# Inverse norms of the second stage: one power on GpSimd in place of a chain on VectorE

## The edit

The inverse norms move from VectorE to GpSimd, where a maximum and one power with an exponent of -0.5 stand in place of twelve operations. The exponent is a tile filled once. GpSimd now waits for the sums of squares, and in slots with t = 0 for the variances. VectorE keeps the moments of the layer norm and the product of mean and inverse deviation, for which it now waits for GpSimd.

```diff
-RN_STEPS = 1 + RSQRT_STEPS
+RN_STEPS = 2
...
-    nt = sb("nt", [P, 2, 2 * HEADS + NT])
+    minus_half = sb("minus_half", [P, 2 * HEADS + NT])
...
             def inverse_norms(i, t):
 
-                lo, hi = 0 if live(i) else 2 * HEADS, 2 * HEADS
-                if live(i):
-                    dve.wait_ge(ssqd, 2 * (NT * i + t) + 2)
                 if live(i - 2) and t == 0:
                     moments(i - 2)
-                    hi += NT
-                s = ssq[:, t % 2, lo:hi]
-                steps = [lambda: dve.tensor_scalar(s, s, 1e-24, None, ALU.max)]
-                steps += rsqrt_steps(dve, s, rn[:, t, lo:hi], nt[:, 0, lo:hi], nt[:, 1, lo:hi])
-                assert len(steps) == RN_STEPS
-
-                before = NT * i + t if live(i) else TILES * DEPTH + i - BATCHES
-                for k, make in enumerate(steps):
-                    make().then_inc(newt, 1)
-                    dve.wait_ge(newt, RN_STEPS * before + k + 1)
-                if hi > 2 * HEADS:
-                    dve.scalar_tensor_tensor(nmean[:, :], mv[:, :, 0], -1.0, rn[:, 0, 2 * HEADS:hi],
+                    before = NT * i if live(i) else TILES * DEPTH + i - BATCHES
+                    dve.wait_ge(newt, RN_STEPS * (before + 1))
+                    dve.scalar_tensor_tensor(nmean[:, :], mv[:, :, 0], -1.0, rn[:, 0, 2 * HEADS:],
                                              ALU.mult, ALU.mult).then_inc(lnc, 1)
...
+            def inverse_norms(i, t):
+
+                lo, hi = 0 if live(i) else 2 * HEADS, 2 * HEADS
+                if live(i):
+                    wait_apart(pool, passed["pool"], ssqd, 2 * (NT * i + t) + 2)
+                if live(i - 2) and t == 0:
+                    wait_apart(pool, passed["pool"], lnc, LN_STEPS * (i - 2) + 3)
+                    hi += NT
+                s = ssq[:, t % 2, lo:hi]
+                before = NT * i + t if live(i) else TILES * DEPTH + i - BATCHES
+                pool.tensor_scalar(s, s, 1e-24, None, ALU.max).then_inc(newt, 1)
+                pool.wait_ge(newt, RN_STEPS * before + 1)
+                pool.tensor_tensor(rn[:, t, lo:hi], s, minus_half[:, lo:hi], ALU.pow).then_inc(newt, 1)
...
+            pool.memset(minus_half[:, :], -0.5)
...
                     for j in range(4):
                         add(i, t, j)
+                    inverse_norms(i, t)
                     for j in range(4):
                         normalize(i, t, j)
...
             layer(DEPTH - 1)
+            for i in range(BATCHES, BATCHES + 2):
+                inverse_norms(i, 0)
```

## The computation

```python
for i in range(DEPTH):                                   # DEPTH = 6
    x = attn_layer(shift_tokens(x), Wqkv[i], q_scale[i], k_scale[i], Wo[i]) + x
    x = ffn_layer(shift_tokens(x), ln_g[i], ln_b[i], W1[i], b1[i], W2[i], b2[i]) + x
...
def l2norm(t):
    return t / jnp.maximum(jnp.linalg.norm(t, axis=-1, keepdims=True), 1e-12)
...
# in attn_layer: 16 heads of 64
q = l2norm(q) * qs
k = l2norm(k) * ksc
q = q * cos * scale + rotate_half(q) * sin * scale
k = k * cos * inv + rotate_half(k) * sin * inv
out = local_attention(q, k, v)                           # windows of 32, looking one window back
...
# in ffn_layer
xn = (x - mu) / jnp.sqrt(var + 1e-05) * g + bln
```

## Baseline

| | before |
|---|---|
| median time | 2822.16 us |
| the profiled execution, span | 2810.8 us |
| TensorE (PE) busy in the span | 2566.4 us, 91% |
| VectorE (DVE) busy | 1957.9 us, 70% |
| ScalarE (ACT) busy | 1422.2 us, 51% |
| GpSimd (POOL) busy | 919.0 us, 33% |
| 1200 to 1500 us: PE, DVE, ACT, POOL busy of 300 us | 284.43, 209.42, 159.58, 121.58 us |
| granted TensorE clock there | 0.98 |
| POOL addition of rotary products, 128x512 | 384 times, 1271 ns |
| POOL multiplication by the inverse norms, 128x512 | 384 times, 1043 ns |

### One profiled run, no edit

How to read it: one execution, slowest core, us unless ns; L and a number is a source line. 1 busy time by engine, 2 the same in 40 slices (tenths; PEclk the granted TensorE clock), 3 DMA queues, 4 the chain that set the end, 5 groups by cost and what they waited for, 6 DMA issues and landing times. The chain is left out here.

```text
span 2810.8 us, 89519 instructions
## 1 busy us (share of the span) xinstructions
PE 2566.4 (91%) x33762; PEld 1828.0 (65%) x33762; DVE 1957.9 (70%) x4991; ACT 1422.2 (51%) x2938; POOL 919.0 (33%) x910
## 2 busy tenths in 40 slices
PE   4999989599999999999999999999999999999995
PEld 3555555366676667666766676667666766676774
DVE  6668778687676667666766676667666766676762
ACT  1546446144464446454644564456444644564554
POOL 0000000354443334433434343344333443343430
PEclk8799999799999999999999999999999999999998
DMA  4000000022211122211132111321112121112121
GB/s 130 21 1 1 1 1 1 1 59 82 57 45 51 49 76 58 58 49 49 45 90 57 49 45 51 89 57 45 51 49 86 48 58 49 49 45 59 50 63 35
DMA packets 119534, 137.68 MB, mean 49 GB/s; under 512 B 53845, under 2 KB 66521, under 8 KB 118377
## 3 DMA queue, kind: packets, MB, share of 16 engines
q1 hardware_dynamic: 119144, 131.97, 17.5%
HBM read 24.26 MB, written 1.09 MB: 9 GB/s over the span
## 5 line engine op out<-in xcount | busy, mean ns | idle before, releaser
L1391 POOL TENSOR_TENSOR b_qk<-b_rotA,b_rotB 128x512 f32<-128x512 f32 x384 | 486.9, 1271 | 726.9 <-DVE b_rotB L1243 726.9
L1238 DVE TENSOR_TENSOR b_rotA<-bank,tab 128x512 f32<-128x512 f32 x384 | 264.8, 690 | 524.5 <-ACT b_sq L1121 521.4
L1399 POOL TENSOR_TENSOR b_qk<-b_qk,b_rn 128x512 f32<-128x512 f32 x384 | 388.3, 1043 | 555.8 <-DVE b_rn L194 555.8
L1121 ACT ACTIVATE b_sq<-bank 128x512 f32<-128x512 f32 x384 | 229.8, 599 | 652.0 <-PE bank L888 652.0
L888 PE MATMUL bank<-W,b_xT 128*128 (+1 forms) x768 | 427.6, 640 | 11.6 <-DVE b_rotB L1243 10.2
L962 PE MATMUL bank<-b_kT,b_qT 64*32 64x64 f32 x12288 | 377.9, 227 | 43.5 <-issue 43.5
L962 PEld LDWEIGHTS bank<-b_kT,b_qT 64*32 64x32 f32 x12288 | 343.1, 113 | 104.1 <-issue 104.1
L979 PE MATMUL bank<-b_vp,b_pT 64*32 64x64 f32 x12288 | 379.8, 218 | 0.0
L979 PEld LDWEIGHTS bank<-b_vp,b_pT 64*32 64x32 f32 x12288 | 333.5, 107 | 44.0 <-issue 31.2
L903 PEld LDWEIGHTS bank<-ident,b_qk 128*128 128x128 f32 x1536 | 194.9, 143 | 205.3 <-issue 194.1
L1243 DVE TENSOR_TENSOR b_rotB<-bank,tab 128x512 f32<-128x512 f32 x384 | 261.0, 680 | 0.0
(11 more groups left out here) (155 smaller groups left out, 3746.1 us busy)
## 6 DMA issues: line engine op xcount, KB each, us to landing
b_vp<-b_v SPq DMA_DIRECT2D x576, 128.0 KB, 2.4
b_vp<-b_v SPq DMA_DIRECT2D x336, 64.0 KB, 2.4
W<-in_L_ffn_Wqkv SPq DMA_DIRECT2D x6, 1536.0 KB, 6.7
bias<-bias_rows SPq DMA_DIRECT2D x4, 1024.0 KB, 10.1
W<-in_L_ffn_Wo SPq DMA_DIRECT2D x6, 512.0 KB, 7.5
b_xs<-y SPq DMA_DIRECT2D x24, 128.0 KB
b_xs<-y SPq DMA_DIRECT2D x24, 127.0 KB
WF<-b_next_WF SPq DMA_DIRECT2D x5, 537.0 KB, 3.6
```

The lines of the kernel that those rows point to most:

```text
L1121: act.activation(sq[:, j, :], PJ[j % 2][:, :], ACT.Square).then_inc(sq_ev, 1)
L1238: dve.tensor_tensor(rotA[:, j % 2, :].rearrange("p (h d) -> p h d", d=DH), bank.rearrange("p (h d) -> p h d", d=DH), table(kind).unsqueeze ...
L1391: pool.tensor_tensor(qk[:, t % 2, j, :], rotA[:, j % 2, :], rotB[:, j % 2, :], ALU.add).then_inc(added, 1)
L1399: pool.tensor_tensor(half, half, scale, ALU.mult).then_inc(normd, 1)
```

## Expected

The prediction took TensorE to bound the second stage, so VectorE's freed 253 us would gain nothing there; a few microseconds from the first and last slots gave 2822 - 3 = 2819 us, with a range of 2806 to 2862 us.

## On the chip

Slower: a run takes 4.5% more time than it did.

The kernel after takes 2944.09 us (median of two runs, 2941.83 to 2946.34), against 2822.16 us before. The ratio is 1.0449, with a 95% interval of 1.038 to 1.0518: about 4.5% slower. The profiled execution spans 2939.6 us in place of 2810.8 us, 128.8 us more.

What follows compares the result with a forecast made beforehand.

Steps and rivals of the forecast that it cites:

- What bounds, and what the old chain was worth: Second stage: TensorE bounds, busy 284.43 us of every 300; VectorE loses 253 us of time that nobody waited for.
- A few microseconds: First and last slots, where TensorE isn't full: a gain of 3 us, from 2822 to 2819 us.
- The cost of the power: GpSimd, no row with a power: estimated 1 to 3 us on 32 columns with the maximum ahead of it.
- The slack in ordinary slots: Behind the chain: 2.64 + 0.08 + 2.76, about 5.5 us for maximum and power before TensorE is late.
- The slot with t = 0: One slot in four, tighter: layer norm's transpose loaded about 1.2 us after it is done; VectorE waits for the power, residual behind.
- a 4 us power: Only the layer norm's slot would slide, by 0.9 us or so, 24 times: 2840 us.
- The range: Whole kernel: 2806 to 2862 us; chances 0.06 faster by over 2%, 0.74 within 2%, 0.20 slower by over 2%.
- The strongest way to a slower time: GpSimd's power almost element by element: 8.2 us for both operations, each slot 2.7 us late, 259 us, about 3080 us.

## Looking back

### Why the prediction was wrong

A slot below is one step of the pipeline, in which a tile of 128 tokens enters; t counts the four tiles of a sequence, and a pair is one sequence in one layer. TensorE makes its mask products once in each slot, so the time between them is a slot's length.

**What bounds, and what the old chain was worth: right for the full slots.** The prediction said that TensorE bounds the second stage and that nobody waited for the 2.64 us of VectorE's chain. That holds over the stretch it read, 1200 to 2600 us. With the power replaced by a multiplication of the same shape, and all else as in the changed kernel, TensorE's mask products stand 21.52 and 21.16 us apart in two successive full slots, the same as before the change. The whole time was 2803.56 us against 2815.58 us, ratio 0.9956 (0.9936 to 0.9976). A few microseconds had been forecast from the first and last slots; some 12 came. Of these 5.2 us are seen in the first two slots, where TensorE had waited 2.52 and 2.02 us for the scalings behind the chain in the kernel before, so there it was waited for. Where the others come from stays open: the profiled span of that run is 2813.9 us, the longest of its ten, and 9.1 us longer than before up to the first mask product.

**The cost of the power: mis-sized, the step that failed.** The maximum and the power had been put at 1 to 3 us on 32 columns, an estimate reached from GpSimd's 128x512 addition of 1.27 us. They took 0.29 + 5.45 us on 32 columns and 0.30 + 6.15 us on 36. An addition gives no bound for a power: 2.5 ns a column against 158 ns, some 60 times as much. The Trainium skill, "GPSIMD Engine Reference", section 4.1 (Engine selection), advises VectorE for elementwise work of two inputs and calls GpSimd about 2 times slower there. This trace has 1271 ns for GpSimd's 128x512 addition beside 690 ns for VectorE's 128x512 multiplication, 1.8 times, so it agrees for plain arithmetic; the power's 5452 ns lie far outside that ratio.

**The slack in ordinary slots: right in form.** The budget before TensorE would be late was about 5.5 us for both operations. From the maximum's start to the end of the power they took 2020.64 - 2014.81 = 5.83 us, and TensorE was late by a little, in the slot with t = 1 alone: 0.16 us of idling and a slot longer by 0.38 us. With the layer norm's columns put back on VectorE, so that the wait for their power was gone, the kernel took 2838.88 us, ratio 1.0093 (1.0066 to 1.0119). Of that rest 11.2 us lie in the first three slots, which the prediction had counted on for a gain.

**The slot with t = 0: seen, and priced too low.** The prediction named that VectorE itself waits for the power there with the attention residual behind it, but gave a price only to the layer norm and only for a 4 us power. That price, 0.9 us, doesn't follow from its own rows either: 4 - 2.64 - 1.2 leaves 0.2 us. These are the rows of the kernel before on which the residual's slack rests:

```profile
1999.94 0.17 DVE L1288 TENSOR_SCALAR b_ssq<-b_mv 128x4 f32<-128x4 f32 x1
...
2002.87 0.16 DVE L1273 SCALAR_TENSOR_TENSOR b_nmean<-b_mv,b_rn 128x4 f32<-128x4 f32 x1
...
2003.14 0.59 PE L952 MATMUL bank<-masks,identb 128*128 128x512 bf16 x2
...
2004.19 0.28 DVE L1325 TENSOR_TENSOR y<-bank,y 128x128 f32 x1
...
2005.38 1.13 PE L888 MATMUL bank<-W,b_xT 128*128 x2
```

The residual ended at 2004.47 and the projection that needs it began at 2005.38, a slack of 0.91 us. VectorE's product of mean and deviation moved from 2.76 us to 6.76 us behind the variances, 4.0 us. VectorE reached the variances 0.3 us earlier, 3.50 us ahead of the mask product and not 3.20, and 4.0 - 0.91 - 0.30 = 2.8 us was to be expected; 2.77 us was measured.

**The main cause of the measured outcome** is this: in one slot of four the power of 36 columns, 6.15 us on GpSimd, holds up what TensorE needs next, through VectorE's wait for it (the residual) and through the layer norm. From mask product to mask product that slot takes 2018.36 - 1992.44 = 25.92 us, against 2024.66 - 2003.14 = 21.52 us, 4.40 us more. The power of 36 columns runs 22 times, and 22 times 4.40 us is 97 us (added up slot by slot, 96 us) of the 128.8 us by which the spans differ. Of the others 11.3 us are in the first three slots and 8 us in the slots with t = 1; 8.1 us lie ahead of the first mask product, and no run ties them to the change. The experiment with the layer norm's 4 columns back on VectorE takes the main part away: it brings the ratio from 1.0449 to 1.0093, about four fifths of the loss, although 96 powers of 5.45 us stay on GpSimd. Doing those 4 columns first on GpSimd (1.03 us) brings it to 1.0174, and moving VectorE's wait behind the residual only to 1.0367, for then TensorE waits 2.05 us at the layer norm's transpose.

**The clock: missing from the sum.** Of the 4.40 us, 2.77 are the wait. Most of the rest is slower running: from that projection's start to the next projection's start TensorE needs 2002.74 - 1997.53 = 5.21 us, against 2009.04 - 2005.38 = 3.66 us for the same operations before, 1.55 us more. The granted clock is 0.58 over the stretch behind the wait, most of it at the 1.2 GHz level, where before it was 1.00, the 2.4 GHz level. The Trainium skill, "TensorE: Matmul & The Clock Gate", Part 1 ("What's actually happening"), describes these two levels, set by how busy the engine has recently been; the trace agrees on the levels, with 1.00 in the wait of 2.77 us and 0.58 behind it. Such a wait doesn't always bring the clock down: in two of the 22 slots it stayed at 1.00 behind a wait of 2.78 or 2.73 us, and these slots took 24.36 and 24.33 us, so the clock's part is about 1.6 us each time. The stretch behind the first of these two waits:

```profile
1111.00:1115.00 4.00, 4.00 (x80) 3.21 (x79) 1.57 (x4) 2.63 (x6) 2.65 (x4) 1.00 0.00 0
```

The kernel before had the price of a slower clock in its own trace, once in each pair. There, behind idling of 2.47 us and, 0.77 us of work later, of 1.95 us, the granted clock reads 0.69:

```profile
2074.90:2080.00 5.10, 5.07 (x85) 4.20 (x86) 0.00 (x0) 0.68 (x2) 0.00 (x0) 0.69 0.08 18
```

**The range.** The strongest way to a slower time was drawn up for 8.2 us in every slot, 3080 us, with 0.20 for all slower cases. At 5.8 to 6.5 us for both operations the outcome lies between that case and the one for 4 us, 2840 us, and the range's upper end of 2862 us had been set as though the power's cost were known, when no row had a power at all.

### What to carry to other kernels

An operation that no row of the profile has can't be priced from another operation of the same engine: one unmeasured term needs a range as wide as its outcomes, or a measurement first. When work leaves a busy engine for an idle one, compare the latency of the new path with the slack of each consumer, the tightest slot first, and look for an engine that now waits in order with something urgent behind it. Count freed time only where somebody waited for it: here 222 us of VectorE's time bought at most some 12 us. Look for such waits in the slots in which the pipeline fills too, and not in the full ones alone.

### What the runs showed of the hardware

- GpSimd's float32 power over 128 partitions took 1027, 5452 and 6153 ns on 4, 32 and 36 columns, about 158 ns a column between the first two. A multiplication of 32 columns in its place took 238 ns.
- The twelve dependent VectorE operations on 32 columns took 2.64 us, less than half of that one power.
- Behind idling of about 2.8 us (the changed kernel) and 2.05 us (VectorE's wait behind the residual) in slots with t = 0 TensorE's granted clock read 0.58 and 0.50 for the next few microseconds. It wasn't so each time: in 2 of 22 such slots of the changed kernel it stayed at 1.00. Behind an idling of 1.45 us (the 4 columns first) it stayed at 1.00.
